# Centring released three steps earlier in the blur, and two raw buffers instead of three in the snake's offset stage

## Chip, cores and metric

One core of a Trainium2 chip. The metric is the device time of one launch in microseconds (us). The engines are TensorE (PE in the rows, its weight loads PEld), VectorE (DVE), ScalarE (ACT), GpSimd (POOL) and SyncE (SP), which here only issues DMAs.

## What is computed

The input x is 8 images of 32 channels, 128x128, float32. Four residual blocks follow one another, each on the group-normalised input of the block (one group per channel):

```
x = x + blur(gn(x))                     # 11x11 Gaussian, depthwise
x = x + gate(gn(x))                     # 3x3 conv, silu, batch norm, channel gate
x = x + snake(gn(x))                    # deformable along y, 9 taps
x = x + dcn(gn(x))                      # 3x3 deformable convolution
```

The snake needs an offset field first. A 3x3 convolution gives 18 channels per image, these are group-normalised over pairs of channels and go through tanh; the first nine are used:

```
off = conv3x3(x, w_off) + b_off
off = tanh(group_norm(off, gamma, beta, groups=9))
y_off = off[:, :9]
```

## The kernel before

Everything is float32. Engines run separate instruction queues and meet at semaphores (`wait_ge`, `then_inc`). A call of `Space` holds buffers and semaphores for one stage; at its end the semaphores are cleared and all engines meet at a barrier, so stages don't overlap. `build` runs: weights and tables, `blur` (once, all images), `gate_conv`, `gate_scale`, and then twice (g = 0, 1, four images each) `residual`, `snake_offsets`, `snake`, `residual`, `dcn_offsets`, `dcn_dense`.

**blur** works on 16 chunks of 16 image-channels. A chunk sits as 128 rows (partitions) x 16 planes x 128 columns in one of four buffers `xs`. Per chunk t:

- DVE `measure(t)`: 16 `bn_stats` (L229), 16 `bn_aggr` (L234), signals `mv_ready`.
- PE `row_mean(t)` (L290) averages the row means over the partitions into PSUM.
- DVE `spread(t)`: copies the mean to SBUF (L242, signals `mean_kept`), then d = row mean - mean (L245), d = d*d (L247), e = d + row variance (L251, signals `spread_ready`). Each of these three is a 128x16 `tensor_tensor` whose two inputs lie in SBUF, and each waits for the one before.
- POOL `centre(t)` (L163): one 128x2048 `tensor_tensor` that subtracts the mean from the chunk into `cen`. It waits for `spread_ready`.
- PE `row_spread(t)` (L296) averages e; ACT takes the root (L177), DVE inverts it (L255).
- PE `along_h` (L306) and `along_w` (L315): four quarters each, with the ACT copy L186 between them.
- DVE `finish(t)` (L264): 16 `scalar_tensor_tensor` of 128x128, out of PSUM, scaled, added to `xs`.

The orders of the queues are written out. DVE: measure(t+1), spread(t+1), finish(t), invert(t+1). PE within chunk t: along_h(0), along_h(1), along_w(0), along_h(2), along_w(1), row_mean(t+1), along_h(3), along_w(2), row_spread(t+1), along_w(3). The first and last four chunks are unrolled, the eight between are a hardware loop of two rounds of four, whose waits compare with registers.

**snake_offsets** works on the four images of a group, `b` = 0 to 3, each in `NU` = 8 units. For an image, ACT (three quarters, L663) and DVE (five, L647) move the input into two buffers for the convolution (`RowConv.move`; there are two such pairs, so the moves for b+1 run during b, ACT's after units 0, 2 and 4). PE convolves unit by unit into four PSUM banks (L657) and waits for `raw_ready` of the unit four back. ACT adds the bias and writes the unit to `raw[b % 3]` (L1166), DVE measures it (L1213). During image b+1, DVE does `spread(b)` at unit 1 (ahead of that unit's measurement, behind that of unit 0) and `coefficients(b)` at unit 2; PE does the two small matmuls L1131 after unit 1 and L1135 after unit 2; ACT does the root L1152 after unit 2 and the two halves of tanh, in place in `raw`, after units 3 and 5 (L1157). SP then stores the nine wanted channels of the four quarters to `steps` in DRAM, four DMAs per image (L1123). With three buffers, only image 3 has to wait for a store, that of image 0.

Of the kernel before, what the change touches and what calls it, by code (L numbers as in the profile page):

```python
# [14 lines left out]
B, C, H, W = 8, 32, 128, 128  # L15
P = 128
GI = P // C
# [37 lines left out]
def blur(nc, x, sigma, x1):  # L55
# [12 lines left out]
    with ExitStack() as ctx:  # L68
        s = Space(nc, ctx, "blur")
        xs = [s.sb(f"x{i}", [P, NB, W]) for i in range(SLOTS)]  # L70
        cen = [s.sb(f"centred{i}", [P, NB, W]) for i in range(2)]
        st = [s.sb(f"stats{i}", [P, NB, 6]) for i in range(2)]
# [6 lines left out]
        half = s.sb("half", [P, Q, BANK])  # L79
# [22 lines left out]
        stored = [s.sem(f"stored{i}") for i in range(SLOTS)]  # L102
# [4 lines left out]
        mean_kept = s.sem("mean_kept")  # L107
        spread_step = s.sem("spread_step")
        spread_ready = s.sem("spread_ready")
# [42 lines left out]
        @block.gpsimd  # L152
        def _(pool):
            pool.iota(dist[:, :], pattern=[[1, P]], base=0, channel_multiplier=-1,
                      allow_small_or_imprecise_dtypes=True).then_inc(iota_done, 1)
            pool.iota(ax[:, :], pattern=[[1, K]], base=-R, channel_multiplier=0,
                      allow_small_or_imprecise_dtypes=True).then_inc(iota_done, 1)

            def centre(t, slot, before, last):
                pool.wait_ge(spread_ready, t + 1)  # L160
                if before >= 2:
                    pool.wait_ge(half_ready, (t - 1) * Q)
                pool.tensor_tensor(cen[slot % 2][:, :, :], xs[slot][:, :, :], mean[slot % 2][:, :].unsqueeze(2).to_broadcast((P, NB, W)),  # L163
                                   ALU.subtract).then_inc(centred, 1)

            in_fours(pool, centre)
# [922 lines left out]
def snake_offsets(nc, k, xn, steps, g):  # L1089


    with ExitStack() as ctx:
        s = Space(nc, ctx, f"snakeoff{g}")
        conv = RowConv(s, xn, PAD, PAD, k.w_off2)
        NU = conv.NU
        raw = [s.sb(f"raw{i}", [P, conv.NI, W]) for i in range(3)]
        st = [s.sb(f"stats{i}", [P, NU, 6]) for i in range(2)]
        mv = s.sb("mean_var", [P, GI, 2])
        gm = s.sb("group_mean", [P, GI])
        d = s.sb("d", [P, GI])  # L1100
        e = s.sb("e", [P, GI])
        std = s.sb("std", [P, GI])
        coef = s.sb("coef", [P, GI, 2])
        p_stat = s.ps("stat", [P, 2, GI])
        chain = s.sem("vector_chain")
        raw_ready = s.sem("raw_ready")
        stats_done = s.sem("stats_done")
        mean_in = s.sem("mean_in")
        mean_ready = s.sem("mean_ready")
        var_in = s.sem("var_in")  # L1110
        var_ready = s.sem("var_ready")
        std_ready = s.sem("std_ready")
        coef_ready = s.sem("coef_ready")
        tanh_ready = s.sem("tanh_ready")
        stored = [s.sem(f"stored{i}") for i in range(3)]
        block = ctx.enter_context(nc.Block())

        @block.sync
        def _(sp):
            for b in range(GI):  # L1120
                sp.wait_ge(tanh_ready, 2 * b + 2)
                for q in range(4):
                    sp.dma_start(steps[:, b, q::4, :], raw[b % 3][32 * q:32 * q + 9, :, :]).then_inc(stored[b % 3], 16)  # L1123
            for slot in range(3):
                sp.wait_ge(stored[slot], 64 * len(range(slot, GI, 3)))

        @block.tensor
        def _(pe):
            def mean(b):
                pe.wait_ge(mean_in, b + 1)  # L1130
                pe.matmul(p_stat[:, 0, b:b + 1], k.pair_mean, mv[:, b, 0:1], start=True, stop=True).then_inc(mean_ready, 1)  # L1131

            def variance(b):
                pe.wait_ge(var_in, b + 1)
                pe.matmul(p_stat[:, 1, b:b + 1], k.pair_mean, e[:, b:b + 1], start=True, stop=True).then_inc(var_ready, 1)  # L1135

            for b in range(GI):
                conv.wait_moved(pe, b)
                for u in range(NU):
                    if b * NU + u >= conv.BANKS:  # L1140
                        pe.wait_ge(raw_ready, b * NU + u - conv.BANKS + 1)
                    conv.convolve(pe, b, u)
                    if b > 0 and u in (1, 2):
                        (mean, variance)[u - 1](b - 1)
            mean(GI - 1)
            variance(GI - 1)

        @block.scalar
        def _(act):
            def root(b):  # L1150
                act.wait_ge(var_ready, b + 1)
                act.activation(std[:, b:b + 1], p_stat[:, 1, b:b + 1], ACT.Sqrt, bias=k.eps[:, :]).then_inc(std_ready, 1)  # L1152

            def squash(b, half):
                act.wait_ge(coef_ready, b + 1)
                x = raw[b % 3][:, half * (conv.NI // 2):(half + 1) * (conv.NI // 2), :]
                act.activation(x, x, ACT.Tanh, bias=coef[:, b, 1:2], scale=coef[:, b, 0:1]).then_inc(tanh_ready, 1)  # L1157

            conv.move(act, act_copy(act), conv.moved_act, conv.OF_ACT, 0)
            for b in range(GI):  # L1160
                for u in range(NU):
                    v = b * NU + u
                    act.wait_ge(conv.conv_done, v + 1)
                    if b >= 3 and u == 0:
                        act.wait_ge(stored[b % 3], 64 * (b // 3))
                    act.activation(raw[b % 3][:, u * conv.UI:(u + 1) * conv.UI, :].rearrange("p i w -> p (i w)"), conv.bank(b, u)[:, :],  # L1166
                                   ACT.Identity, bias=k.vec('L2_conv_b_off')).then_inc(raw_ready, 1)
                    if b > 0 and u in (2, 3, 5):
                        (root, lambda x: squash(x, 0), lambda x: squash(x, 1))[(2, 3, 5).index(u)](b - 1)
                    if b + 1 < GI:  # L1170
                        conv.move(act, act_copy(act), conv.moved_act, conv.OF_ACT, b + 1, u)
            root(GI - 1)
            squash(GI - 1, 0)
            squash(GI - 1, 1)

        @block.vector
        def _(dve):
            n = [0]

            def link(ins):  # L1180
                n[0] += 1
                ins.then_inc(chain, 1)
                dve.wait_ge(chain, n[0])

            def aggregate(b):
                dve.wait_ge(stats_done, (b + 1) * NU)
                dve.bn_aggr(mv[:, b, :], st[b % 2][:, :, :].rearrange("p u s -> p (u s)")).then_inc(mean_in, 1)

            def spread(b):
                c = slice(b, b + 1)  # L1190
                dve.wait_ge(mean_in, b + 1)
                dve.wait_ge(mean_ready, b + 1)
                link(dve.tensor_copy(gm[:, c], p_stat[:, 0, c]))
                link(dve.tensor_tensor(d[:, c], mv[:, b, 0:1], gm[:, c], ALU.subtract))
                link(dve.tensor_tensor(d[:, c], d[:, c], d[:, c], ALU.mult))
                dve.tensor_tensor(e[:, c], d[:, c], mv[:, b, 1:2], ALU.add).then_inc(var_in, 1)

            def coefficients(b):
                c = slice(b, b + 1)
                dve.wait_ge(std_ready, b + 1)  # L1200
                link(dve.reciprocal(std[:, c], std[:, c]))
                link(dve.tensor_tensor(coef[:, b, 0:1], std[:, c], k.vec('L2_conv_gn_off_g'), ALU.mult))
                link(dve.tensor_tensor(d[:, c], gm[:, c], coef[:, b, 0:1], ALU.mult))
                dve.tensor_tensor(coef[:, b, 1:2], k.vec('L2_conv_gn_off_b'), d[:, c], ALU.subtract).then_inc(coef_ready, 1)

            conv.move(dve, dve.tensor_copy, conv.moved_dve, conv.OF_DVE, 0)
            for b in range(GI):
                for u in range(NU):
                    v = b * NU + u
                    if b > 0 and u in (1, 2):  # L1210
                        (spread, coefficients)[u - 1](b - 1)
                    dve.wait_ge(raw_ready, v + 1)
                    dve.bn_stats(st[b % 2][:, u, :], raw[b % 3][:, u * conv.UI:(u + 1) * conv.UI, :].rearrange("p i w -> p (i w)")).then_inc(stats_done, 1)  # L1213
                    if b + 1 < GI:
                        conv.move(dve, dve.tensor_copy, conv.moved_dve, conv.OF_DVE, b + 1, u)
                aggregate(b)
            spread(GI - 1)
            coefficients(GI - 1)
# [1267 lines left out]
```

## Time and profile before

| | |
|---|---|
| time, median of 3 runs | 3165.42 us (3164.36 to 3165.68) |
| the profiled run's own time | 3165.68 us |
| span of the profiled execution | 3163.2 us, 86,811 instructions |
| busy PE, DVE, ACT, POOL | 79%, 63%, 56%, 36% of the span |
| mean granted TensorE clock | 0.899 of 2.4 GHz |
| blur, from its first measurement to the start of the next stage's loads | 76.3 to 257.6 us |
| snake_offsets | 546.5 to 666 us (g = 0), 1884 to 2004 us (g = 1) |

The share of an engine over the whole span says little here, because the stages run one behind the other with different limits; each stage is read by itself. The profiled run's time is 2.5 us longer than its span, for what lies before the first and after the last instruction. In the rows, the number behind an instruction's group in brackets is how long its engine was idle before it, and what ended that.

### The profile page before, as it was taken

The numbers are of one execution on the slowest core, as the hardware profiler recorded it, in microseconds if no ns is written. First come the engines' busy times: TensorE is split into PE (matmuls) and PEld (weight loads), VectorE is DVE, ScalarE is ACT, GpSimd is POOL, SyncE is SP. The second block draws the span as 40 slices with busy tenths as digits, with TensorE's granted clock in tenths as the row PEclk, the third lists the DMA queues.
The fourth block names the chain that finished last, engine by engine and source line by source line (L and its number), as shares of the span: only waits on it lengthen the run. The fifth ranks groups of instructions, "written<-read, shape, count | busy, mean of one in ns | idle before, by whom it ended". The sixth has DMA issues, their size and how long they took to land. (4 is left out here: it accounts for less than half of the span.)

```text
span 3163.2 us, 86811 instructions
## 1 busy us (share of the span) xinstructions
PE 2492.2 (79%) x38693; PEld 1489.5 (47%) x38693; DVE 1979.8 (63%) x2903; ACT 1766.6 (56%) x1863; POOL 1153.4 (36%) x804
## 2 busy tenths in 40 slices
PE   1775990959999529599999909599994386999998
PEld 0773340337777402255555503377773123555555
DVE  5894548735555466377777577455554754777775
ACT  1222545835555458377676658355554674666665
POOL 0330001035555227444444210355551264444442
PEclk7997995979999869699999959799997696999999
DMA  2578605111111442122222251111115321222221
GB/s 57 156 199 134 99 9 212 14 25 30 35 27 26 152 188 56 57 83 83 83 83 83 64 217 16 26 30 32 26 26 186 157 60 53 83 83 84 84 83 61
DMA packets 244229, 257.76 MB, mean 81 GB/s; under 512 B 79572, under 2 KB 174344, under 8 KB 243848
## 3 DMA queue, kind: packets, MB, share of 16 engines
q1 hardware_dynamic: 234632, 218.58, 25.4%
q0 software_dynamic: 9216, 33.56, 2.6%
q8 instruction: 305, 5.00, 0.7%
q14 instruction: 76, 0.62, 0.1%
HBM read 153.52 MB, written 98.57 MB: 80 GB/s over the span
## 5 line engine op out<-in xcount | busy, mean ns | idle before, releaser
L2192 PE MATMUL dense_spread<-dense_cp,kept_spread_yx 32*128 32x512 f32 x2432 | 479.5, 666 | 68.8 <-DVE dense_cp L2351 61.5
L1462 ACT ACTIVATE snake_samp<-snake_s 128x1024 f32<-128x1024 f32 x320 | 321.0, 1023 | 300.6 <-PE snake_s L1392 300.5
L2371 DVE TENSOR_TENSOR dense_hat<-dense_spread,dense_hat 128x1024 f32<-128x1024 f32 x256 | 301.6, 1220 | 247.8 <-PE dense_spread L2192 247.8
L1525 DVE TENSOR_SCALAR snake_hat<-snake_spread 128x1024 f32<-128x1024 f32 x256 | 301.5, 1220 | 205.7 <-PE snake_spread L1370 205.7
L2296 ACT ACTIVATE dense_hat<-dense_spread 128x1024 f32<-128x1024 f32 x256 | 248.8, 1022 | 285.7 <-PE dense_spread L2192 279.5
L1392 PE MATMUL snake_s<-snake_hat,snake_xt 64*64 64x128 f32 x10240 | 338.6, 275 | 19.2 <-ACT snake_samp L1462 19.0
L2316 ACT ACTIVATE dense_samp<-dense_s 128x864 f32<-128x864 f32 (+1 forms) x384 | 299.2, 833 | 78.3 <-PE dense_s L2242 78.1
L2242 PEld LDWEIGHTS dense_s<-dense_hat,dense_xt 64*64 64x64 f32 x11264 | 267.5, 133 | 145.5 <-issue 95.5
L1392 PEld LDWEIGHTS snake_s<-snake_hat,snake_xt 64*64 64x64 f32 x10240 | 286.5, 134 | 85.2 <-issue 42.1
L657 PE MATMUL dcnoff_acc<-dcnoff_low,kept_w_off 128*64 128x512 f32 x384 | 172.7, 604 | 182.7 <-DVE dcnoff_high L647 178.2
L2242 PE MATMUL dense_s<-dense_hat,dense_xt 64*64 64x108 f32 x11264 | 308.4, 257 | 0.5
L2254 PE MATMUL dense_s<-dense_samp,kept_w_dcn 64*64 64x264 f32 x4608 | 285.0, 388 | 3.6 <-ACT dense_samp L2316 3.6
L657 PE MATMUL snakeoff_acc<-snakeoff_low,kept_w_off 128*64 128x512 f32 x384 | 172.9, 607 | 141.8 <-DVE snakeoff_high L647 139.4
L2192 PEld LDWEIGHTS dense_spread<-dense_cp,kept_spread_yx 32*128 32x128 f32 x2432 | 144.0, 190 | 223.0 <-DVE dense_hat L2371 67.6
L1407 PE MATMUL snake_s<-snake_samp,kept_w_dsc 64*64 64x256 f32 x4096 | 247.5, 380 | 0.2
L2254 PEld LDWEIGHTS dense_s<-dense_samp,kept_w_dcn 64*64 64x64 f32 x4608 | 164.1, 133 | 161.7 <-ACT dense_samp L2316 53.5
L2172 POOL COPY dense_step<-dense_rows 128x176 f32<-128x176 f32 x64 | 32.8, 513 | 507.3 <-DVE dense_xt L2364 507.2
L1330 POOL TENSOR_TENSOR snake_step<-xn 128x1240 f32<-128x1240 f32 (+1 forms) x64 | 176.3, 2755 | 102.6 <-DVE snake_xt L1517 93.1
L1338 POOL TENSOR_TENSOR snake_xt<-snake_xt,kept_of_pair 128x1280 f32<-128x1280 f32 x64 | 148.5, 2320 | 162.6 <-ACT snake_xt L1456 162.6
L1370 PE MATMUL snake_spread<-snake_rw,kept_spread_y 32*128 32x256 f32 x2048 | 152.3, 413 | 69.6 <-DMA snake_rw<-steps 59.5
L657 PEld LDWEIGHTS dcnoff_acc<-dcnoff_low,kept_w_off 128*64 128x64 f32 x384 | 51.3, 138 | 295.9 <-ACT dcnoff_low L663 183.9
L1407 PEld LDWEIGHTS snake_s<-snake_samp,kept_w_dsc 64*64 64x64 f32 x4096 | 147.5, 133 | 70.5 <-issue 21.2
(325 smaller groups left out, 4704.8 us busy)
## 6 DMA issues: line engine op xcount, KB each, us to landing
dense_cp<-offs SPq DMA_DIRECT2D x576, 56.0 KB
x<-blur_x SPq DMA_DIRECT2D x16, 1024.0 KB, 5.1
pre<-snake_ob SPq DMA_DIRECT2D x32, 512.0 KB, 3.8
dense_xr<-x SPq DMA_DIRECT2D x64, 256.0 KB, 3.2
out<-dense_xr SPq DMA_DIRECT2D x64, 256.0 KB, 2.5
gateconv_low<-x SPq DMA_DIRECT2D x24, 512.0 KB, 9.5
dense_cp<-offs SPq DMA_DIRECT2D x256, 48.0 KB
offs<-dcnoff_cm SPq DMA_DIRECT2D x64, 144.0 KB
```

The lines of the kernel that those rows point to most:

```text
L657: ins = pe.matmul(self.bank(b, u)[2 * C * high:2 * C * (high + 1), :], self.w[:, dx, :], self.rows[high][b % 2][:, u * self.UI:(u + 1) * s ...
L1330: pool.tensor_tensor(step[:, :, 0:n].rearrange("p x q -> p q x"), xn[:, r0 + 1:r0 + 1 + n, c0:c0 + SU], xn[:, r0:r0 + n, c0:c0 + SU], ALU. ...
L1392: ins = pe.matmul(banks[64 * j:64 * j + 64, bp, m * P:(m + 1) * P], xt[u % 2][r, v, :, :].rearrange("p b c -> p (b c)"), strided(hat[u % 2 ...
L1407: ins = pe.matmul(banks[64 * bp:64 * bp + 64, to, 0:256], k.w_dsc[r, t, r], samp[u % 2][r, bp, m0:m0 + SW // 2, slot, :], start=False, sto ...
L1462: act.activation(samp[u % 2][:, :, i * MS:(i + 1) * MS, :, :].rearrange("p b m t h -> p b (m t h)"), sample_at(u, i)[:, :, :], ACT.Copy).t ...
L1525: ins = dve.tensor_scalar(strided(hat[u % 2][:, 0:1], GUARD + (4 * tau + 2 * half) * SW * SR, [[8, 2], [SW * SR, 2], [SR, SW], [1, 8]]), s ...
L2192: return pe.matmul(bank[:, :], k.spread_yx[r, kind, :], cp[u % 2][r, tile, :], start=True, stop=True)
L2242: ins = pe.matmul(strided(banks[64 * v:64 * v + 64, bp, 0:1], at * PW, [[2 * width, K2], [width, 2], [1, PW]]), xt[u % 2][r, 2 * n + v, :, ...
L2254: ins = pe.matmul(banks[64 * bp:64 * bp + 64, v, 0:2 * PC], k.w_dcn[r, t, r], samp[r, bp, SLOT[t], :, :].rearrange("p r x -> p (r x)"), st ...
L2296: act.activation(hat[u % 2][:, t:t + 2, :, 0:W].rearrange("p t r x -> p (t r) x"), p_hat[pair][:, :, :].rearrange("p t (r x) -> p (t r) x" ...
L2316: act.activation(samp[:, :, :, :, n0 * PW:(n0 + nn) * PW].rearrange("p b t r x -> p b (t r) x"), sample_at(u, i)[:, :, 0:nn * PN].rearrang ...
L2371: dve.tensor_tensor(h, p_hat[pair][:, :, :].rearrange("p t (r x) -> p (t r) x", x=W), h, ALU.mult).then_inc(main_ready, 1)
```

## The change

In the blur, `centre(t)` waits for the kept mean and no longer for e. In `snake_offsets`, `raw` has two buffers in place of three, and one semaphore counts the stores in place of three; ACT waits ahead of unit 0 of image b from b = 2 on, for all stores up to image b - 2.

```diff
--- before.py
+++ after.py
@@ blur, block.gpsimd
             def centre(t, slot, before, last):
-                pool.wait_ge(spread_ready, t + 1)
+                pool.wait_ge(mean_kept, t + 1)
                 if before >= 2:
                     pool.wait_ge(half_ready, (t - 1) * Q)
@@ snake_offsets
-        raw = [s.sb(f"raw{i}", [P, conv.NI, W]) for i in range(3)]
+        raw = [s.sb(f"raw{i}", [P, conv.NI, W]) for i in range(2)]
-        stored = [s.sem(f"stored{i}") for i in range(3)]
+        stored = s.sem("stored")
@@ block.sync
                 for q in range(4):
-                    sp.dma_start(steps[:, b, q::4, :], raw[b % 3][32 * q:32 * q + 9, :, :]).then_inc(stored[b % 3], 16)
-            for slot in range(3):
-                sp.wait_ge(stored[slot], 64 * len(range(slot, GI, 3)))
+                    sp.dma_start(steps[:, b, q::4, :], raw[b % 2][32 * q:32 * q + 9, :, :]).then_inc(stored, 16)
+            sp.wait_ge(stored, 64 * GI)
@@ block.scalar
-                    if b >= 3 and u == 0:
-                        act.wait_ge(stored[b % 3], 64 * (b // 3))
-                    act.activation(raw[b % 3][:, u * conv.UI:(u + 1) * conv.UI, :].rearrange("p i w -> p (i w)"), conv.bank(b, u)[:, :],
+                    if b >= 2 and u == 0:
+                        act.wait_ge(stored, 64 * (b - 1))
+                    act.activation(raw[b % 2][:, u * conv.UI:(u + 1) * conv.UI, :].rearrange("p i w -> p (i w)"), conv.bank(b, u)[:, :],
                                    ACT.Identity, bias=k.vec('L2_conv_b_off')).then_inc(raw_ready, 1)
```

The other uses of `raw[b % 3]` (tanh, measurement) become `raw[b % 2]`.

## Rows read from the trace of the kernel before

**Rows 1.** Busy time per stretch: blur, then snake_offsets of g = 0.

```profile
76.00:257.00 181.00, 133.97 (x1088) 127.77 (x1088) 150.62 (x850) 42.58 (x80) 57.73 (x16) 0.95 0.62 172
...
546.00:666.00 120.00, 88.72 (x400) 30.20 (x400) 70.98 (x87) 88.68 (x63) 0.00 (x0) 0.87 0.16 20
```

**Rows 2.** Timeline, one chunk of the blur: start, us, engine, line, instruction, [idle before].

```profile
153.75 1.17 DVE L234 BATCH_NORM_AGGREGATE blur_mean_var<-blur_stats 128x2 f32<-128x6 f32 x16 [0.15 <-DVE blur_stats L229]
...
155.40 0.17 DVE L242 COPY blur_mean<-blur_stat 128x16 f32<-128x16 f32 x1 [0.49 <-PE blur_stat L290]
155.61 0.18 DVE L245 TENSOR_TENSOR blur_d<-blur_mean_var,blur_mean 128x16 f32<-128x16 f32 x1
155.82 0.17 DVE L247 TENSOR_TENSOR blur_d<-blur_d 128x16 f32<-128x16 f32 x1
...
156.03 0.18 DVE L251 TENSOR_TENSOR blur_e<-blur_d,blur_mean_var 128x16 f32<-128x16 f32 x1
...
156.37 3.61 POOL L163 TENSOR_TENSOR blur_centred<-blur_x,blur_mean 128x2048 f32<-128x2048 f32 x1 [6.68 <-PE blur_half L306]
...
160.11 2.05 PE L306 MATMUL blur_half<-blur_band,blur_centred 128*128 128x128 f32 x16 [1.75 <-POOL blur_centred L163]
...
164.04 1.17 DVE L234 BATCH_NORM_AGGREGATE blur_mean_var<-blur_stats 128x2 f32<-128x6 f32 x16 [0.15 <-DVE blur_stats L229]
```

**Rows 3.** A line's instructions (ns, min/median/max), and timeline rows beside a POOL instruction.

```profile
L264 DVE SCALAR_TENSOR_TENSOR blur_x<-blur_out,blur_rstd,blur_x x256: 339/341/352, 94.3 to 251.0; 128x128 f32<-128x128 f32 x128
...
L2385 DVE SCALAR_TENSOR_TENSOR dense_xr<-dense_mod,kept_par,dense_xr x64: 750/2485/2496, 1340.0 to 3156.0; 128x512 f32<-128x512 f32 x64
...
1512.85 1.92 POOL L2166 TENSOR_TENSOR dense_rows<-xn 128x816 f32<-128x816 f32 x1
...
1512.84 2.48 DVE L2385 SCALAR_TENSOR_TENSOR dense_xr<-dense_mod,kept_par,dense_xr 128x512 f32<-128x512 f32 x1
```

**Rows 4.** Timeline, first and last chunk of the blur.

```profile
93.54 0.17 DVE L242 COPY blur_mean<-blur_stat 128x16 f32<-128x16 f32 x1 [5.53 <-PE blur_stat L290]
...
242.56 2.05 PE L306 MATMUL blur_half<-blur_band,blur_centred 128*128 128x128 f32 x16 [1.58 <-POOL blur_centred L163]
```

**Rows 5.** Timeline of ACT in snake_offsets, g = 0.

```profile
599.55 2.08 ACT L1157 ACTIVATE snakeoff_raw<-snakeoff_raw,snakeoff_coef 128x2048 f32<-128x2048 f32 x1
601.53 1.83 ACT L1166 ACTIVATE snakeoff_raw<-snakeoff_acc,kept_par 128x512 f32<-128x512 f32 x3
...
622.87 2.08 ACT L1157 ACTIVATE snakeoff_raw<-snakeoff_raw,snakeoff_coef 128x2048 f32<-128x2048 f32 x1
...
624.86 1.83 ACT L1166 ACTIVATE snakeoff_raw<-snakeoff_acc,kept_par 128x512 f32<-128x512 f32 x3
```

**Rows 6.** Busy time per stretch at the end of image 0's store (last columns: DMA share, GB/s).

```profile
613.00:613.25 0.25, 0.25 (x4) 0.07 (x2) 0.25 (x1) 0.25 (x1) 0.00 (x0) 1.00 0.17 37
613.25:615.00 1.75, 1.75 (x12) 0.60 (x10) 1.72 (x2) 1.71 (x3) 0.00 (x0) 1.00 0.00 0
```

**Rows 7.** Timeline of PE and DVE in snake_offsets, g = 0.

```profile
607.67 0.38 PE L1135 MATMUL snakeoff_stat<-snakeoff_e,kept_const 128*128 128x1 f32 x2 [0.27 <-DVE snakeoff_e L1196]
...
627.17 0.64 DVE L1213 BATCH_NORM_STATS2 snakeoff_stats<-snakeoff_raw 128x6 f32<-128x512 f32 x1
628.10 0.16 DVE L1193 COPY snakeoff_group_mean<-snakeoff_stat 128x1 f32<-128x1 f32 x1 [0.29 <-PE snakeoff_stat L1131]
...
630.65 0.38 PE L1135 MATMUL snakeoff_stat<-snakeoff_e,kept_const 128*128 128x1 f32 x2
```

**Rows 8.** Busy time per stretch (seventh column: granted clock), and PE after a gap.

```profile
289.00:291.00 2.00, 0.13 (x1) 0.13 (x1) 1.97 (x5) 0.00 (x0) 0.00 (x0) 0.60 1.25 175
291.00:296.00 5.00, 5.00 (x14) 1.60 (x14) 1.00 (x5) 0.00 (x0) 0.00 (x0) 0.50 1.26 176
296.00:297.00 1.00, 1.00 (x6) 0.49 (x6) 0.00 (x0) 0.39 (x1) 0.00 (x0) 0.89 1.27 173
...
290.87 0.58 PE L763 MATMUL gateconv_stat<-gateconv_mean_var,kept_const 128*128 128x1 f32 x2 [4.01 <-DVE gateconv_mean_var L852]
```

More of the change, by code:

```diff
@@ L1155, in squash @@
                 act.wait_ge(coef_ready, b + 1)
-                x = raw[b % 3][:, half * (conv.NI // 2):(half + 1) * (conv.NI // 2), :]
+                x = raw[b % 2][:, half * (conv.NI // 2):(half + 1) * (conv.NI // 2), :]
                 act.activation(x, x, ACT.Tanh, bias=coef[:, b, 1:2], scale=coef[:, b, 0:1]).then_inc(tanh_ready, 1)
@@ L1212, in _ @@
                     dve.wait_ge(raw_ready, v + 1)
-                    dve.bn_stats(st[b % 2][:, u, :], raw[b % 3][:, u * conv.UI:(u + 1) * conv.UI, :].rearrange("p i w -> p (i w)")).then_inc(stats_done, 1)
+                    dve.bn_stats(st[b % 2][:, u, :], raw[b % 2][:, u * conv.UI:(u + 1) * conv.UI, :].rearrange("p i w -> p (i w)")).then_inc(stats_done, 1)
                     if b + 1 < GI:
```

## The prediction, made before the changed kernel ran

> **What bounds the kernel now.** I first read busy time per stretch [rows 1]. In the blur DVE is busy 150.6 of 181 us and PE 134.0; in snake_offsets PE and ACT are both busy 88.7 of 120 us, so there each of the two can set the pace, and DMA moves 20 GB/s. Then I read the timelines. In a steady chunk of the blur [rows 2] two starts of the same DVE instruction lie 164.04 - 153.75 = 10.29 us apart, and DVE's only pause of note is the 0.49 us in which PE makes the mean. So DVE sets the chunk. POOL centres from 156.37 to 159.98 and PE waits 1.75 us for that, but PE has that time: it is DVE that PE waits for at the next mean.
>
> **Edit 1, the earlier release: what it seems to give.** In a steady chunk the mean is kept at 155.40 + 0.17 = 155.57, e at 156.21, and POOL starts 0.16 us after e. Released by the mean, it could start at 155.73, 0.64 us earlier. DVE's order does not contain POOL's result; only where DVE waits for PE and PE for POOL is there a gain: in the first chunk (DVE idle 5.53 us before the copy at 93.54) and in the last (PE's start at 242.56) [rows 4]. That is at most 2 x 0.64 = 1.3 us. It adds no instruction and no DMA.
>
> **Edit 1, what it triggers.** Before, POOL's 3.61 us instruction began when DVE's three small subtractions, products and sums were over. Now it is ready while DVE still has d*d and e to do, both with two SBUF inputs. Does that cost? The two nearest cases of the trace [rows 3] differ. `finish` (L264) has one input in PSUM and one in SBUF and runs mostly beside this very POOL instruction: 339/341/352 ns, no effect. L2385 has two SBUF inputs: 750 ns at the least, but 2485 in the median; it starts with POOL's L2166 (1512.84 and 1512.85) and ends at 1515.32, 0.55 us after POOL's end at 1514.77. So DVE stands until POOL is through, and then does its work. I count 56 of the 64 instances of L2385 beside such a POOL instruction and 8 that are not, which are the short ones. The price in the blur lies between 0 (if like L264) and POOL's whole duration (if like L2385); by kind of operands d*d is like L2385, so I take the latter.
>
> The Trainium skill (SBUF — State Buffer, Who interferes with whom) says that a DVE instruction with two SBUF inputs contends with a GpSimd instruction that reads SBUF, and that whichever issues first holds the shared interface for the whole instruction. The trace agrees that one of them stands still: 2485 against 750 ns. It is less exact on who wins: POOL's instruction starts 10 ns after DVE's [rows 3] and DVE is still the one that stands. If the first always won and DVE kept the interface through all three small instructions, edit 1 would cost nothing; that result is a rival below.
>
> Step by step: the copy ends at 155.57, d runs 155.61 to 155.79 and POOL becomes ready at 155.73, inside it. POOL takes the interface at 155.79, when d is done, and holds it to 159.40. d*d, due at 155.82, ends at about 159.40 + 0.17 = 159.57, e at 159.79 instead of 156.21: **+3.58 us** on DVE. Behind it on DVE's queue stand finish(t), invert and measure(t+2), whose length does not change, and PE's row_spread with along_w(3) behind it. All start later by the same amount, so a chunk takes 10.29 + 3.58 = 13.87 us. This holds for the 14 spreads t = 1 to 14: 14 x 3.58 = 50.1. For t = 0 DVE has 5.53 us of slack, but PE's row_spread(0) stands ahead of along_h(0), so PE starts some 0.5 us later: +0.5. For t = 15 PE starts along_h(15) behind row_spread(15) and along_w(14, 3), 1.4 us after e; that is 156.21 to 160.11 = 3.9 us before and 1.4 us now, so 3.58 - 3.9 + 1.4 = 1.1: +1.1. Blur: +51.7 us. The gain of 1.3 is gone in it.
>
> **PE's clock in the blur.** PE now reaches row_spread about 1 us after e; with e 3.58 later it pauses some 2.5 us for it, and about 2.7 us for the next mean. After a pause of 4.01 us PE ran at 0.50, the lower of its two levels (1.2 GHz), for some 5 us of unbroken work before it came back to 2.4 GHz [rows 8]; a pause of 1.75 us in every chunk cost nothing [rows 1, 2]: the mean clock of the blur is 0.95, the rest being its start. 2.5 us lies between. At half clock a chunk of PE work, 134.0 / 16 = 8.4 us, would take up to 16.8 against 13.87, but unbroken work brings the clock back, so PE can't stay there. I take 0.3 us a chunk (the mean's matmuls are on DVE's path and double), 14 x 0.3 = 4 us; ends 0 and 14 x (16.8 - 13.87) = 41, the latter unlikely for the reason given. Blur with this: +56.
>
> **Edit 2, two raw buffers.** ACT now has to wait ahead of unit 0 of images 2 and 3 for the stores of images 0 and 1. Image 0's tanh ends at 599.55 + 2.08 = 601.63 [rows 5] and only then SP issues the four DMAs; their traffic ends at 613.25 [rows 6], so a store takes 11.6 to 11.8 us, I take 11.7. ACT wanted to write unit 0 of image 2 as the last of three instructions that end at 603.36, that is at 602.7. It now waits until 613.3: **10.6 us**. Before, image 0's store was needed only by image 3 at 626.0, long after it had landed. Behind the wait on ACT stand the moves for image 3 and the tanh of image 1, so all of ACT shifts by 10.6. Is there slack elsewhere? DVE's spread(1) stands behind its measurement of unit 0 of image 2, and PE's L1135 behind that spread: DVE and PE shift by the same 10.3 to 10.6 (PE's L1135 [rows 7] from 607.67 to about 618). Nothing is given back here.
>
> Image 1's tanh ends at 622.87 + 2.08 = 624.95, now 635.6; its store lands at 647.3. ACT wanted unit 0 of image 3 at 626.0, now 636.7, and waits another 10.6, together 21.3. DVE then has 0.69 (ACT's write) + 0.69 (measurement) + 4 x 0.2 (spread) to do, so PE's L1135 of image 2 starts at 649.5 instead of 630.65 [rows 7]: PE shifts by 18.9. From there to the end of image 3 PE sets the pace (88.7 us for 32 units [rows 1], 2.8 each, and ACT has no moves left), so the stage is longer by 18.9 if nothing else happens. But PE stood idle before that for some 8 us (units 0 to 2 of image 3 are done by 630.65 + 10.6 = 641.3). As after the other pause [rows 8] it starts at 0.50 and stays there 3 to 5 us, which loses half of that, 1.7 to 2.6 us; with the doubled L1135 I take 2.4. One stage: +21.3; two stages: **+42.6**; ends 2 x 18.5 = 37 and 2 x 22.5 = 45. The final store, the barrier and snake behind it are as before. One semaphore instead of three saves a few clears: nothing against this.
>
> The Trainium skill (TensorE: Matmul & The Clock Gate, Why this matters for your kernels) advises against long pauses between bursts of matmuls since the clock falls in them. The trace agrees, with 0.50 after 4.01 us [rows 8]; without it edit 2 would come to 37.8 instead of 42.6.
>
> **Sum.** Profiled run 3165.7 + 56 + 42.6 = 3264.3. The median is 0.3 us below the profiled run's own time: 3264 us, +3.1%.
>
> **Rivals.** (A) The port does not matter in the blur: d*d and e are only 128x16 and slip in ahead of POOL, or DVE keeps its turn. For: every small DVE instruction of the blur beside POOL keeps its time. Against: none of those has two SBUF inputs. Then the blur is -1.3 to 0 and the sum 3165.7 - 1 + 42.6 = 3207. (B) POOL is too late in part of the chunks, since the looped ones release it 0.08 us later than the unrolled ones: 8 of 16 spared, 3264 - 8 x 3.6 = 3235. (C) PE falls to half clock and sets the chunk in the blur, to the upper end above: up to 3300. (D) The other side: the stores land before ACT comes. That needs a landing within 602.7 - 601.6 = 1.1 us where it takes 11.7; and if at the same time PE, not DVE, set the blur's chunk, 16 x 0.64 = 10 us would be gained: 3155. It decides the sign only below 1.1 us, so it is barely possible. (E) The second wait of edit 2 is absorbed: PE's pace in image 3 would have to hide it; it hides 2.4 us of 21.3, as worked out; were it all, 3264 - 21 = 3243.
>
> **How the numbers follow.** The forecast 0.78, A 0.09, B 0.05, C 0.04, D 0.01, E 0.03. The forecast's own range is 3250 to 3282 (clock in the blur 0 to 18, stores 37 to 45, a port price of 3.4 to 3.7 a chunk). The range 3236 to 3286 takes in E and part of B and C and leaves out A, D and the tails: some 8 in 10. 0.2% is 6.3 us, about what a measurement can tell from no change. Only D could come out faster or the same: faster 0.01, same 0.01, slower 0.98.
>
> **What would show it.** Blur: L247 (or L251) with a median near 3.7 us instead of 0.17; L163 starting inside L245; DVE's aggregation 13.9 us apart; the blur about 55 us longer. If L247 keeps 0.17, A is right. Snake_offsets: ACT idle before L1166 for 10.6 us twice per stage, released by a DMA; PE's L1135 at +10 and +19 us; granted clock below 1.0 behind PE's second pause; 120 us become about 141. The forecast fails above all if who gets the shared interface is decided otherwise than in the trace of before [rows 3].

## The result, and the profile after

The changed kernel takes 3255.56 us (median of 4 runs, 3253.47 to 3257.26); the kernel before, run beside it, 3164.89 us (4 runs, 3162.53 to 3165.68). The ratio is 1.0287, 95% interval 1.0274 to 1.0301: 2.9% slower. The forecast was 3264 us. The span grew from 3163.2 to 3253.9 us, by 90.7.

| stretch | before, us | after, us | difference | forecast |
|---|---|---|---|---|
| blur, first load issued to the next stage's first load | 64.86 to 257.59 | 64.52 to 306.38 | +49.1 | +56 |
| from there to ACT's first move of snake_offsets, g = 0 | 257.59 to 542.72 | 306.38 to 589.74 | -1.8 | 0 |
| snake_offsets, first move to snake's first load, g = 0 | 542.72 to 673.43 | 589.74 to 742.25 | +21.8 | +21.3 |
| the same, g = 1 | 1880.46 to 2011.33 | 1948.35 to 2100.80 | +21.6 | +21.3 |

The three small DVE instructions of the blur and POOL's centring, from the lists of their lines in the changed kernel (ns: min/median/max):

```profile
L245 DVE TENSOR_TENSOR blur_d<-blur_mean_var,blur_mean x16: 174/174/176, 81.6 to 284.6; 128x16 f32<-128x16 f32 x16
...
L247 DVE TENSOR_TENSOR blur_d<-blur_d x16: 3472/3518/3574, 81.8 to 284.9; 128x16 f32<-128x16 f32 x16
...
L251 DVE TENSOR_TENSOR blur_e<-blur_d,blur_mean_var x16: 174/176/176, 85.3 to 288.4; 128x16 f32<-128x16 f32 x16
...
L163 POOL TENSOR_TENSOR blur_centred<-blur_x,blur_mean x16: 3606/3607/3608, 81.7 to 284.7; 128x2048 f32<-128x2048 f32 x16
```

d*d (L247) has the same 128x16 elements as its neighbours and takes twenty times as long, in each of the 16 chunks. Its neighbours and POOL's instruction are as before. The timeline of one chunk answers to [rows 2]:

```profile
202.80 0.17 DVE L242 COPY blur_mean<-blur_stat 128x16 f32<-128x16 f32 x1 [0.49 <-PE blur_stat L290]
203.01 0.17 DVE L245 TENSOR_TENSOR blur_d<-blur_mean_var,blur_mean 128x16 f32<-128x16 f32 x1
203.14 3.61 POOL L163 TENSOR_TENSOR blur_centred<-blur_x,blur_mean 128x2048 f32<-128x2048 f32 x1 [10.50 <-DVE blur_mean L242]
203.22 3.56 DVE L247 TENSOR_TENSOR blur_d<-blur_d 128x16 f32<-128x16 f32 x1
...
206.81 0.17 DVE L251 TENSOR_TENSOR blur_e<-blur_d,blur_mean_var 128x16 f32<-128x16 f32 x1
...
207.04 0.61 PE L296 MATMUL blur_stat<-blur_e,blur_mean_w 128*128 128x16 f32 x2 [1.27 <-DVE blur_e L251]
...
209.33 3.62 PE L306 MATMUL blur_half<-blur_band,blur_centred 128*128 128x128 f32 x16
...
216.47 0.17 DVE L242 COPY blur_mean<-blur_stat 128x16 f32<-128x16 f32 x1 [0.49 <-PE blur_stat L290]
```

POOL starts inside L245. L247 is due 0.04 us after L245 and ends at 206.78, 0.03 us after POOL at 206.75. From copy to copy a chunk now takes 216.47 - 202.80 = 13.67 us instead of 10.29 [rows 2]. DVE's pause ahead of the copy is still 0.49: DVE sets the pace as before, and PE's slower clock (below) stays hidden in such a chunk.

The copy of the mean also divides the blur into its steady part and its two ends. For t = 1 and t = 15 it starts in the changed kernel, and for t = 15 in the kernel before (t = 1 is in [rows 4]), at

```profile
93.11 0.17 DVE L242 COPY blur_mean<-blur_stat 128x16 f32<-128x16 f32 x1 [1.96 <-PE blur_stat L290]
...
284.43 0.17 DVE L242 COPY blur_mean<-blur_stat 128x16 f32<-128x16 f32 x1 [0.49 <-PE blur_stat L290]
```

```profile
238.02 0.17 DVE L242 COPY blur_mean<-blur_stat 128x16 f32<-128x16 f32 x1 [0.49 <-PE blur_stat L290]
```

From t = 1 to t = 15 the blur took 144.48 us and takes 191.32: +46.84, which is 14 times the 3.34 us that L247 has gained in the median (3.518 against 0.174). Ahead of t = 1 it is 0.1 us shorter, from the copy of t = 15 on 2.4 us longer.

In snake_offsets, the waits of ACT in the stage of g = 0, and ACT's timeline (line numbers of this stage are one lower than before). The first two rows are the waits for the stores; they answer to [rows 5], where ACT had no pause at these places. In the last row ACT waits for PE:

```profile
ACT snakeoff_raw L1165 <- DMA steps<-snakeoff_raw: 21.8, 2, 10.9
ACT snakeoff_raw L1165 <- PE snakeoff_acc L657: 16.2, 7, 5.6
...
660.69 0.69 ACT L1165 ACTIVATE snakeoff_raw<-snakeoff_acc,kept_par 128x512 f32<-128x512 f32 x1 [10.89 <-DMA steps<-snakeoff_raw]
...
694.98 1.84 ACT L1165 ACTIVATE snakeoff_raw<-snakeoff_acc,kept_par 128x512 f32<-128x512 f32 x3 [10.86 <-DMA steps<-snakeoff_raw]
...
702.43 0.69 ACT L1165 ACTIVATE snakeoff_raw<-snakeoff_acc,kept_par 128x512 f32<-128x512 f32 x1 [4.04 <-PE snakeoff_acc L657]
```

What this does to PE, with the two small matmuls of [rows 7] and the granted clock (seventh column) behind the second:

```profile
665.29 0.58 PE L1134 MATMUL snakeoff_stat<-snakeoff_e,kept_const 128*128 128x1 f32 x2 [10.88 <-DVE snakeoff_e L1195]
...
697.09 0.58 PE L1134 MATMUL snakeoff_stat<-snakeoff_e,kept_const 128*128 128x1 f32 x2 [7.48 <-DVE snakeoff_e L1195]
...
697.00:702.00 5.00, 4.91 (x14) 1.89 (x16) 1.88 (x7) 1.38 (x2) 0.00 (x0) 0.54 0.00 0
702.00:716.00 14.00, 11.18 (x53) 3.64 (x49) 4.48 (x10) 9.87 (x9) 0.00 (x0) 0.97 0.16 20
```

Measured from the first move of the stage (542.72 and 589.74), the two lie 10.6 and 19.4 us later than before: 665.29 - 607.67 - 47.02 and 697.09 - 630.65 - 47.02. The first takes 0.58 us too where it took 0.38, so PE is at half clock behind both pauses.

### The profile page after: what moved, and what is told of

Read it like the earlier page. It is cut to its first block and busy times, and to the rows that moved or that the text cites. A ratio compares the mean times of both kernels' runs of the same rounds, so it can differ in the third digit from the quotient of the medians.

```text
span 3253.9 us, 86811 instructions
## 1 busy us (share of the span) xinstructions
PE 2535.6 (78%) x38693; PEld 1524.4 (47%) x38693; DVE 2033.3 (62%) x2903; ACT 1766.8 (54%) x1863; POOL 1152.9 (35%) x804
## 5 line engine op out<-in xcount | busy, mean ns | idle before, releaser
L657 PE MATMUL snakeoff_acc<-snakeoff_low,kept_w_off 128*64 128x512 f32 x384 | 181.2, 632 | 139.4 <-DVE snakeoff_high L647 139.4
L657 PE MATMUL snakeoff_acc<-snakeoff_high,kept_w_off 128*64 128x512 f32 x384 | 181.2, 632 | 0.0
```

The costliest lines, as they stand in the source:

```text
L657: ins = pe.matmul(self.bank(b, u)[2 * C * high:2 * C * (high + 1), :], self.w[:, dx, :], self.rows[high][b % 2][:, u * self.UI:(u + 1) * s ...
```

## Experiments

All are compared with the kernel before, run beside them on the same chip; the intervals are of the ratio to it.

**The two edits one at a time.** e1_release_only has only this:

```diff
-                pool.wait_ge(spread_ready, t + 1)
+                pool.wait_ge(mean_kept, t + 1)
```

> The kernel before with the blur's release alone changed: centring waits for the kept mean; three raw buffers stay. In the trace of the changed kernel the blur is 49.1 us longer and the stages behind it take back about 2 us. Theory (POOL's centring holds the interface that DVE's d*d needs): +47 us against before, and d*d stands at 3.5 us in all 16 chunks. Rival (the loss comes from ACT's waits on the stores alone and the blur's share is a shift of PE's clock): within 10 us of before.

Measured: 3211.29 against 3161.74 us, ratio 1.0155 (1.014 to 1.0171), +49.6 us. The line list of its trace:

```profile
L247 DVE TENSOR_TENSOR blur_d<-blur_d x16: 3472/3516/3574, 81.4 to 284.1; 128x16 f32<-128x16 f32 x16
```

e2_raw_only is the changed kernel with the first edit undone:

```diff
-                pool.wait_ge(mean_kept, t + 1)
+                pool.wait_ge(spread_ready, t + 1)
```

> The kernel before with two raw buffers and one store semaphore, the blur untouched. Theory (ACT waits twice per stage for a store that lands 11.7 us behind tanh): +43 us against before, two ACT pauses of 10.6 to 10.9 us in each of the two stages, and the two edits add up (47 + 43 = 90). Rival (the two losses are not independent, the longer blur shifts the phase of the clock in the later stages): 38 or less.

Measured: 3208.2 us, ratio 1.0147 (1.0132 to 1.0163), +46.5 us; by stage (first move to snake's first load) +21.7 and +21.2. ACT's pauses are 10.89 and 10.86 us. The blur of e1_release_only is 48.6 us longer (64.25 to 305.55) and the two stages of e2_raw_only 42.9; together 91.5 us, where the changed kernel has 49.1 and 43.4, 92.5. So within 1 us each loss is what it is without the other. The medians add up less well, 49.6 and 46.5 to 96 against 90.7 in the result, but each of these differences is only known to about 5 us.

**Which DVE instructions stand against POOL.** e3_d_in_psum releases POOL by the mean too, but gives no small DVE instruction two inputs in SBUF:

```diff
+        d_p = s.ps("d_psum", [P, 2, NB])
...
-                pool.wait_ge(spread_ready, t + 1)
+                pool.wait_ge(mean_kept, t + 1)
...
-                dve.tensor_tensor(d[:, :], mv[slot % 2][:, :, 0], mean[slot % 2][:, :], ALU.subtract).then_inc(spread_step, 1)
+                dve.tensor_tensor(d_p[:, 0, :], mv[slot % 2][:, :, 0], p_stat[:, 0, slot % 2, :], ALU.subtract)
+                dve.tensor_tensor(d[:, :], mv[slot % 2][:, :, 0], p_stat[:, 0, slot % 2, :], ALU.subtract).then_inc(spread_step, 1)
...
-                dve.tensor_tensor(d[:, :], d[:, :], d[:, :], ALU.mult).then_inc(spread_step, 1)
+                dve.tensor_tensor(d_p[:, 1, :], d_p[:, 0, :], d[:, :], ALU.mult).then_inc(spread_step, 1)
...
-                dve.tensor_tensor(e[:, :], d[:, :], mv[slot % 2][:, :, 1], ALU.add).then_inc(spread_ready, 1)
+                dve.tensor_tensor(e[:, :], d_p[:, 1, :], mv[slot % 2][:, :, 1], ALU.add).then_inc(spread_ready, 1)
```

> The release alone changed, and DVE's small instructions beside POOL's centring changed so that none has two SBUF inputs: d is made twice, once to SBUF and once to PSUM, both from the mean in PSUM; d*d takes one of each and writes to PSUM; e adds that to the variance. One more DVE instruction of about 0.2 us per chunk. Same work otherwise, same start of POOL. Theory (only two SBUF inputs stand against POOL): d*d and e back at 0.2 us, chunk 10.3 + 0.2 = 10.5 us, the whole +2 us against before (15 x 0.21 = 3.2, less 1.3 for the earlier centring). Rival 1 (any DVE instruction started beside POOL's start stands still, or PE's later work is the cause): +47 or more. Rival 2 (a PSUM operand makes them longer): in between.

Measured: 3163.35 us, ratio 1.0002 (0.9993 to 1.0011): the whole loss is gone. One chunk of its timeline:

```profile
155.37 0.18 DVE L246 TENSOR_TENSOR blur_d_psum<-blur_mean_var,blur_stat 128x16 f32<-128x16 f32 x1
155.46 0.16 DVE L247 TENSOR_TENSOR blur_d<-blur_mean_var,blur_stat 128x16 f32<-128x16 f32 x1
155.66 0.18 DVE L249 TENSOR_TENSOR blur_d_psum<-blur_d_psum,blur_d 128x16 f32<-128x16 f32 x1
155.87 0.17 DVE L253 TENSOR_TENSOR blur_e<-blur_d_psum,blur_mean_var 128x16 f32<-128x16 f32 x1
...
155.50 3.61 POOL L164 TENSOR_TENSOR blur_centred<-blur_x,blur_mean 128x2048 f32<-128x2048 f32 x1 [6.89 <-DVE blur_mean L243]
```

POOL is running from 155.50, and the product and the sum start behind it at 155.66 and 155.87 and take 0.18 and 0.17 us. The sum still writes to SBUF, so it is its inputs that count. POOL's early start, or a small DVE instruction beside it, costs nothing that shows here; the second SBUF input does. The additional instruction cost 0.09 us a chunk and not 0.21, as two instructions that don't wait for one another overlap.

**Where POOL is released.** e4_after_d and e5_after_dd are the kernel before with the wait on the first and on the second of the three steps:

```diff
-                pool.wait_ge(spread_ready, t + 1)
+                pool.wait_ge(spread_step, t * 2 + 1)     # e4_after_d
+                pool.wait_ge(spread_step, t * 2 + 2)     # e5_after_dd
```

> The kernel before, but the centring waits for d, the first of the three small DVE instructions. POOL becomes ready while d*d runs, e comes behind. Theory (POOL, once ready, takes the interface in the gap between two DVE instructions): d*d at 0.17 us, e at 3.4 to 3.6 us in all chunks, +48 us against before as with the release by the mean. Rival (a small DVE instruction that is next in the queue goes ahead of POOL): e at 0.17 us, within 2 us of before.

> The kernel before, but the centring waits for d*d done, one DVE instruction ahead of e. POOL becomes ready 0.08 to 0.16 us behind the end of d*d, when e (0.04 to 0.22 us behind it) already runs. Theory (POOL and a two-SBUF-input DVE instruction exclude one another, one that already runs is not stopped): e stays at 0.17 us, POOL starts 0.2 us earlier than before, the whole within 1 us of before. Rival (POOL's readiness alone decides and it comes before e takes the interface): e stands 3.4 us in 14 chunks, +47.

Measured: e4_after_d 3209.81 against 3163.08 us, ratio 1.0147 (1.013 to 1.0164); e5_after_dd 3162.03 against 3161.74, ratio 1.0002 (0.9993 to 1.0011). L247 and L251 of e4_after_d, then L251 of e5_after_dd, each from its own trace:

```profile
L247 DVE TENSOR_TENSOR blur_d<-blur_d x16: 174/174/176, 82.0 to 284.7; 128x16 f32<-128x16 f32 x16
...
L251 DVE TENSOR_TENSOR blur_e<-blur_d,blur_mean_var x16: 3474/3516/3574, 82.2 to 284.9; 128x16 f32<-128x16 f32 x16
```

```profile
L251 DVE TENSOR_TENSOR blur_e<-blur_d,blur_mean_var x16: 174/175/176, 81.7 to 237.5; 128x16 f32<-128x16 f32 x16
```

One step later, one instruction later: the one that stands is the first with two SBUF inputs that comes due once POOL is running. In e5_after_dd the last of them already runs when POOL starts, and there is nothing left to stop.

**Who goes first at a seam.** A seam is the point at which one POOL instruction ends and the next is ready. e8_split_centre has the release by the mean, and POOL's instruction in two halves:

```diff
-                pool.tensor_tensor(cen[slot % 2][:, :, :], xs[slot][:, :, :], mean[slot % 2][:, :].unsqueeze(2).to_broadcast((P, NB, W)),
+                HN = NB // 2
+                pool.tensor_tensor(cen[slot % 2][:, 0:HN, :], xs[slot][:, 0:HN, :], mean[slot % 2][:, 0:HN].unsqueeze(2).to_broadcast((P, HN, W)),
+                                   ALU.subtract)
+                pool.tensor_tensor(cen[slot % 2][:, HN:NB, :], xs[slot][:, HN:NB, :], mean[slot % 2][:, HN:NB].unsqueeze(2).to_broadcast((P, HN, W)),
```

> The release alone changed, and POOL's centring cut into two instructions of half the chunk each (8 planes, 1.8 us), back to back. Both theories keep POOL ahead at the start; they differ at the seam. Theory A (DVE's waiting instruction gets its turn between two POOL instructions): d*d at 1.8 us, e behind it at about 1.9 us. Theory B (POOL's next instruction, ready at the seam, goes first again, as a copy and a subtraction of POOL did ahead of L2385): d*d at 3.6 us or more and e at 0.17 us. In both the whole is +48 to +52 us against before; only if neither small instruction stood still would it be near 0.

Measured: 3207.72 against 3161.15 us, ratio 1.0145 (1.0129 to 1.016). POOL's two lines, then DVE's d*d and e (they are L250 and L254 here):

```profile
161.49 1.90 POOL L164 TENSOR_TENSOR blur_centred<-blur_x,blur_mean 128x1024 f32<-128x1024 f32 x1 [9.84 <-DVE blur_mean L245]
163.34 1.89 POOL L166 TENSOR_TENSOR blur_centred<-blur_x,blur_mean 128x1024 f32<-128x1024 f32 x1
...
161.57 1.84 DVE L250 TENSOR_TENSOR blur_d<-blur_d 128x16 f32<-128x16 f32 x1
163.45 1.82 DVE L254 TENSOR_TENSOR blur_e<-blur_d,blur_mean_var 128x16 f32<-128x16 f32 x1
```

d*d gets through at the seam and e then stands behind the second half, in all 16 chunks: theory A. Cutting POOL's instruction moves the standstill and saves nothing, since each of the two small instructions catches one half.

**The clock behind PE's second pause.** e9_pe_busy is e2_raw_only with PE at work in both of its pauses, in images 2 and 3; the nine matmuls go to a bank that nothing reads:

```diff
+        p_idle = s.ps("idle")
...
+                    if b > 1 and u == 2:
+                        for _ in range(9):
+                            pe.matmul(p_idle[:, :], k.ident, k.const[:, 0:BANK], start=True, stop=True)
                     if b > 0 and u in (1, 2):
                         (mean, variance)[u - 1](b - 1)
```

> Two raw buffers, the blur as before, and in images 2 and 3 PE does nine matmuls of 128x128 by 512 columns into a bank that nobody reads, between unit 2 and the small matmul L1134, in the time in which it otherwise pauses. Nothing else changes, the output is the same. Theory (2.4 us of each stage's loss is PE's half clock behind its second pause): granted clock 1.0 through both stages until image 3 is done, PE's units of image 3 all 2.6 us apart, each stage 1.7 to 2.6 us shorter than with two buffers alone, 3.5 to 5 us in all. Rival (ACT's chain is as long as PE's there, the clock costs nothing): the same as with two buffers alone. If nine matmuls last longer than the pause, the stage grows instead, and L1134 starts later than DVE's result.

Measured: 3203.58 against 3163.08 us, ratio 1.0132 (1.0115 to 1.0149); by stage +19.5 and +19.3 where e2_raw_only has +21.7 and +21.2. The granted clock from 649 to 656 us, the first units of image 3 behind the pause, of e9_pe_busy and then of e2_raw_only:

```profile
649.00:656.00 7.00, 7.00 (x35) 2.40 (x37) 2.19 (x7) 5.11 (x6) 0.00 (x0) 1.00 0.00 0
```

```profile
649.00:656.00 7.00, 7.00 (x26) 2.28 (x27) 2.15 (x7) 2.90 (x4) 0.00 (x0) 0.69 0.00 0
```

PE does more work and the stage is 2.2 and 1.9 us shorter. The interval of the ratio would not show it; the stages in the traces do: in the six traces with three raw buffers and an unchanged store (before, e1, e3, e4, e5 and e8) a stage takes 130.2 to 131.4 us. The gain lies behind the second pause alone, since ACT's second wait ends at the same place without and with the nine matmuls, 105.33 us after the first move of the stage (541.22 and 541.27):

```profile
646.55 1.84 ACT L1165 ACTIVATE snakeoff_raw<-snakeoff_acc,kept_par 128x512 f32<-128x512 f32 x3 [10.86 <-DMA steps<-snakeoff_raw]
```

```profile
646.60 1.84 ACT L1169 ACTIVATE snakeoff_raw<-snakeoff_acc,kept_par 128x512 f32<-128x512 f32 x3 [10.86 <-DMA steps<-snakeoff_raw]
```

**What stands behind the second wait.** e6_spread_early is e2_raw_only with DVE's spread moved from unit 1 to unit 0, ahead of the measurement that ACT's wait holds up:

```diff
-                    if b > 0 and u in (1, 2):
-                        (spread, coefficients)[u - 1](b - 1)
+                    if b > 0 and u in (0, 2):
+                        (spread, coefficients)[u // 2](b - 1)
```

> Two raw buffers, the blur as before, and in the offset stage DVE does spread(b-1) ahead of its measurement of unit 0 of image b instead of behind it. So spread, PE's L1134 and PE's unit 3 don't stand behind ACT's wait any more; PE is then held by the banks only. Theory (behind ACT's second wait it is DVE's queue that holds PE): ACT's two pauses stay at 10.8 us, PE's unit 4 of image 3 starts when ACT has emptied unit 0's bank, some 4.5 us earlier in PE's order than now, and the stage grows by 15 to 18 us instead of 21.5: 3 to 6 us per stage less than with two buffers alone, the whole +33 to +40 us against before. Rival (the landing alone sets the price, whatever stands behind it): the same +46 as with two buffers alone.

Measured: 3193.71 against 3163.08 us, ratio 1.0097 (1.008 to 1.0114), +30.6 us; by stage +15.1 and +15.0, at the low end of the 15 to 18 and below the range given for the whole. ACT's pauses are the same, 21.8 us for two. In the stretch of image 3 PE's pauses are 1.89 us and shorter:

```profile
643.32 0.38 PE L1134 MATMUL snakeoff_stat<-snakeoff_e,kept_const 128*128 128x1 f32 x2
...
648.32 0.64 PE L657 MATMUL snakeoff_acc<-snakeoff_low,kept_w_off 128*64 128x512 f32 x1 [1.89 <-ACT snakeoff_raw L1165]
```

L1134 takes 0.38 us, its time at full clock, where it took 0.58 in the changed kernel. So the order on DVE's queue makes up 6.6 of the 21.7 us of the first stage and 6.2 of the 21.2 of the second. The expectation had counted the earlier unit 3 only and had left out that the clock now stays up (1.00 from 643.3 to 661 us). How the 6.6 us divide between the two was not separated; e9_pe_busy, where the clock stays up in the old order, gains 2.2.

**The store's issue.** e7_two_queues is e2_raw_only with two of the four stores of each image on POOL's queue, and ACT waits for both queues:

```diff
-                for q in range(4):
+                for q in range(2):
                     sp.dma_start(steps[:, b, q::4, :], raw[b % 2][32 * q:32 * q + 9, :, :]).then_inc(stored, 16)
...
+                for q in range(2, 4):
+                    pool.dma_start(steps[:, b, q::4, :], raw[b % 2][32 * q:32 * q + 9, :, :]).then_inc(stored_pool, 16)
```

> Two raw buffers, the blur as before, and of the four DMAs that store an image SP issues two and POOL, which has no other work in this stage, two; ACT waits for both. Same output. Theory (the stall is the store's landing time, and that is set by its 1152 pieces of 512 bytes on few DMA engines, not by the issuing queue): landing stays near 11.7 us, pauses 10 to 12 us, +45 us. Rival (one queue is what makes a store slow): landing near 6 to 8 us, ACT's pauses 5 to 7 us, and the end of each stage 4 to 5 us earlier too: +15 to +25 us.

Measured: 3202.15 against 3163.08 us, ratio 1.0124 (1.0107 to 1.0141); by stage +20.1 and +16.1. Its ACT pauses are 9.61, 10.92, 8.81 and 10.00 us:

```profile
612.12 0.69 ACT L1175 ACTIVATE snakeoff_raw<-snakeoff_acc,kept_par 128x512 f32<-128x512 f32 x1 [9.61 <-DMA steps<-snakeoff_raw]
```

Neither theory as stated: a landing gets 0 to 2 us shorter, far from half. But the two halves of a store don't behave alike. ACT's tanh of image 0 ends at 601.35 us here; the DMA queues (packets, MB, share of 16 engines) from 601 to 608.2 us, and then from 608.2 to 612.5:

```profile
q1 hardware_dynamic: 594, 0.29, 33.3%
q0 software_dynamic: 91, 0.18, 15.7%
...
q0 software_dynamic: 69, 0.12, 24.0%
```

SP's two stores (q1) are done by 608.2, less than 7 us behind tanh, where all four on SP's queue take 11.6. POOL's two are another kind of transfer, 0.30 MB in 160 larger packets, and they are what ACT waits for. So this run changed the kind of half of the transfers together with the queue. Whether two queues of SP's kind would shorten the wait was not tried, and why a store of 590 KB takes 11.6 us stays open.

**A quicker kernel?** e10_both is e5_after_dd with three raw buffers and the last image's four stores shared between SP and POOL:

```diff
-                for q in range(4):
+                for q in range(4 if b < GI - 1 else 2):
...
+            b = GI - 1
+            pool.wait_ge(tanh_ready, 2 * b + 2)
+            for q in range(2, 4):
+                pool.dma_start(steps[:, b, q::4, :], raw[b % 3][32 * q:32 * q + 9, :, :]).then_inc(stored_pool, 16)
```

> Meant to be quicker than before: three raw buffers, centring released by d*d, and of the last image's four stores in each offset stage two issued by POOL, which is idle there. Expected from the runs so far: the blur 1 us shorter as with the release by d*d, the last landing 10.5 in place of 11.8 us as in the run with two queues, twice 1.3: in all 3 to 4 us less, 0.1%, hardly to be told from before by the times. Rival (the store of the last image alone gains nothing by two queues): within 1 us of before.

Measured: 3161.41 against 3161.15 us, ratio 0.9998 (0.9989 to 1.0007). Not to be told from before; the 3 to 4 us were not found. No version here beats the kernel before.

## Why the prediction was right, and where its terms were off

**The earlier release gives nothing by itself.** Shown: DVE sets the chunk, DVE's 0.49 us pause is the same before and after, and with the standstill taken away (e3_d_in_psum, e5_after_dd) the time is that of before within 0.1%.

**POOL's centring stops d*d.** Shown, in place and kind: L247 at 3.5 us, L245 and L251 at 0.17, all 16 chunks; the release alone costs +49.6 us; without the second SBUF input the loss vanishes; one release later the next instruction stands. The row that decided this ahead of time was L2385 [rows 3], a line of another stage with the same kind of operands, against 224 instances of a nearer line with one SBUF input. Both are lines of the same engine and operation; what set them apart was the number of SBUF inputs. No row of the blur before had such an instruction beside POOL, so the prediction had to go by the other stage.

**Its size** was forecast at 3.58 us a chunk and is 3.34 (3.38 in the chunk shown, 13.67 - 10.29). The forecast let POOL start at the end of d and d*d end 0.17 us after POOL. In the trace POOL starts 0.04 us before the end of d and loses nothing by it (3.61 us as ever), and d*d ends 0.03 us behind POOL.

**The ends of the blur** were off in both directions: ahead of t = 1, -0.1 us where +0.5 was forecast, and from the copy of t = 15 on, +2.4 where +1.1 was. -0.1 + 46.8 + 2.4 = 49.1, as measured.

**PE's clock in the blur** was the term that was most off: 0.3 us in each of 14 chunks, +4 us, was forecast, and in these 14 chunks it is 0, as L247 accounts for all of the 46.8. The clock did fall again and again, behind pauses of 1.3 to 2.4 us (2.5 and 2.7 were forecast); its mean over the blur is 0.80 where it was 0.95 [rows 1]. Busy time of that stretch, as there:

```profile
76.00:306.00 230.00, 166.69 (x1088) 160.39 (x1088) 203.95 (x849) 42.58 (x80) 57.71 (x16) 0.80 0.49 135
```

But PE's slack per chunk, 13.67 us against 8.4 us of work at full clock, covered it: in the chunk shown the along_h matmuls ran mostly at half clock (3.62 us for what takes 2.05) and the next mean still came with DVE's pause at 0.49. In the last chunk PE has no DVE work to hide behind, and there the clock is paid. Its along_w after e took 1.14 us before and takes 2.06, and along_h starts 2.35 us after e, not 1.4, and takes 2.50 us:

```profile
239.84 1.14 PE L315 MATMUL blur_out<-blur_band,blur_half 128*128 128x128 f32 x8
```

```profile
289.04 2.06 PE L315 MATMUL blur_out<-blur_band,blur_half 128*128 128x128 f32 x8
...
290.89 2.50 PE L306 MATMUL blur_half<-blur_band,blur_centred 128*128 128x128 f32 x16
```

That is 0.95 + 0.45 = 1.4 us of clock, about what the end of the blur is over its forecast. With 3.34 a chunk and without the 4 us the forecast would have been 3257, 1 us from the median; that it would come so close is partly luck, as the ends and the stages behind the blur were off by -0.6, +1.3 and -1.8 us.

**The two waits of ACT.** Forecast 10.6 us each, measured 10.89 and 10.86. The forecast had ACT go on as soon as the traffic ends; in the trace the last bytes of image 0's store move before 660.25 us (last column, GB/s) and ACT starts at 660.69, some 0.4 us later:

```profile
660.00:660.25 0.25, 0.00 (x0) 0.00 (x0) 0.00 (x0) 0.00 (x0) 0.00 (x0) 0.50 0.13 29
660.25:660.50 0.25, 0.00 (x0) 0.00 (x0) 0.00 (x0) 0.00 (x0) 0.00 (x0) 0.50 0.00 0
```

PE's two small matmuls came 10.6 and 19.4 us late where 10.3 to 10.6 and 18.9 were forecast.

**How a stage gets longer.** It is not that ACT waits 21.8 us and the stage grows by 21.8: in e9_pe_busy and e6_spread_early ACT waits as long, and the stages grow by 19.5 and 15.1. PE sets the pace to the end, as the prediction has it: 19.4 us from the late matmul and 2.2 from the half clock behind it make 21.6 of the 21.8. The forecast's 18.9 + 2.4 = 21.3 had both terms nearly right.

**The clock behind the second pause.** Forecast 2.4 us a stage, measured 2.2 and 1.9 by filling the pause. Here PE sets the pace right behind the pause, so the half clock is paid. The first pause, 10.88 us, brings the clock down as well, and filling it moves nothing: ACT's second wait ends where it did. The Trainium skill (TensorE: Matmul & The Clock Gate, Why this matters for your kernels) advises against pauses between bursts of matmuls. The trace agrees for the clock, 0.54 behind the pause of 7.48 us, and in the blur it fell behind pauses of at most 2.4 us; for the time, following it pays here only where PE is on the path.

**The shared interface.** The Trainium skill (SBUF — State Buffer, Who interferes with whom) speaks of DVE instructions with two SBUF inputs against GpSimd instructions that read SBUF. e3_d_in_psum agrees with it, 0.18 us against 3.5. The same section of the Trainium skill has the order of issue decide who blocks. The prediction held against this that at L2385 POOL starts 10 ns after DVE and wins. It left out that another POOL instruction was still running then, with the same input:

```profile
1512.48 0.40 POOL L2165 COPY dense_rows<-xn 128x272 f32<-128x272 f32 x1
```

It runs to 1512.88, so DVE, at 1512.84, came second, and those rows don't speak against the order of issue. In the blur, too, POOL is running when d*d comes due. What decides at a seam is another matter. In e8_split_centre DVE's instruction had waited 1.8 us and went through; at L2385 it had waited 0.04 us and POOL's next one, L2166, went first. How long it must have waited to get its turn was not measured. The forecast came out right although it had taken DVE to be first at L2385, since its step by step has POOL first in the blur, as it was.

**Not forecast:** the stages between the blur and snake_offsets took 1.8 us less. The same stretch differs from before by +0.2 us in e1_release_only, -0.6 in e2_raw_only, -0.9 in e4_after_d and -1.3 in e8_split_centre, none of which changes it. Its cause wasn't tried; scatter of single executions is likely, but not shown.

## What to carry to other kernels

Before letting GpSimd start earlier, list what VectorE will be doing then: an instruction with two SBUF inputs that comes due meanwhile stands until GpSimd's instruction is through, even one of 0.17 us, and on the engine that sets the pace that is paid every time round. A release put behind the last such instruction, or one operand in PSUM, costs nothing that could be measured here (ratio 1.0002 for either). And when a buffer is taken away, price the wait by the landing of its store, then see what is queued behind the waiting instruction on the other engines: here the reorder of one VectorE step alone saved 30% of that loss. A wait counts by what it makes late, not by its length.

## What the runs showed of the hardware that was not expected

Two independent 128x16 DVE instructions back to back start 0.09 us apart, dependent ones 0.21. A store of 4 x 144 KB in pieces of 512 bytes from 4 x 9 partitions moves its last bytes 11.6 us after it could be issued, and the waiting engine goes on 0.4 us later; with half of it on GpSimd's queue the wait was 0 to 2 us shorter. The instruction that has to wait for the interface ends 0.03 us after POOL's, so most of its own 0.17 us don't come on top of the wait.
